# Loads, column sums, own-score turn and VectorE's order at the head of a graph-attention kernel, with row squares as one product

## What was changed

There are four parts.

- SyncE loads `wseqT` first, in two halves instead of four parts; the small loads `a_col` and `bias_f` are issued by ScalarE. The adjacency loads are issued after the first two reads of the own scores.
- The column sums of the value weights came from three VectorE additions. Now ScalarE sums the rows of the transposed weights while copying them (`accum_out`), VectorE puts each sum on a diagonal, and one matmul with the matrix of means spreads them.
- The own scores are turned right behind the scores of chunk 0, and ScalarE issues their store. VectorE's order is new: sums of squares are a function apart from the variances. GpSimd takes one power early (`pow_first`). TensorE gets `warm_up` matmuls, whose results are not used.
- The squares were three matmuls of 128 columns. Now one matmul of 256 columns multiplies the hi part by hi and lo side by side, and the diagonal is taken with an identity of twice the width, whose second half is 2.0. So lo.hi is counted as a second hi.lo.

```diff
         @block.sync
-            sp.dma_start(a_col[:, :], a_cols).then_inc(a_in, 16)
-            sp.dma_start(bias_f, rows[0:3:2].unsqueeze(0)).then_inc(bias_in, 16)
-            for m in range(K):
-                sp.dma_start(wseqT_f[:, m, :], w_seqT[:, m, :]).then_inc(wseqT_in[m], 16)
+            for half in range(2):
+                ms = slice(2 * half, 2 * half + 2)
+                sp.dma_start(wseqT_f[:, ms, :], w_seqT[:, ms, :]).then_inc(wseqT_in[half], 16)
...
-            for jb in range(JB):
+
+            sp.wait_ge(s1T_out, 16)
+            sp.wait_ge(xlo_done, 3)
+            for jb, heads in ((0, slice(0, 2)), (1, slice(2, 8))):
+                sp.dma_start(s1_rows[:, heads, :], s1T_dram[heads].partition_broadcast(P)).then_inc(s1_rows_in[jb], 16)
                 js = slice(TB * jb, TB * jb + TB)
                 sp.dma_start(adj_f[:, js, :], adjT[:, js, :]).then_inc(adj_in[jb], 16)
-
-
-            sp.wait_ge(s1T_evac, 1)
-            sp.dma_start(s1T_dram, s1T[0:H, :]).then_inc(s1T_out, 16)
-            sp.wait_ge(s1T_out, 16)
-            sp.wait_ge(xlo_done, 3)
-            for q, heads in ((0, slice(0, 2)), (1, slice(2, 8)), (4, slice(8, H))):
-                sp.dma_start(s1_rows[:, heads, :], s1T_dram[heads].partition_broadcast(P)).then_inc(s1_rows_in[q], 16)
+            sp.dma_start(s1_rows[:, 8:H, :], s1T_dram[8:H].partition_broadcast(P)).then_inc(s1_rows_in[4], 16)
...
         @block.gpsimd
+            pool.wait_ge(xhi_done, 2)
+            pool.tensor_tensor(pow_first[:, :], ones_mean[:, 0:CH], minus_half[:, :], ALU.pow)
...
         @block.tensor
+            def warm_up(n):
+
+                for _ in range(n):
+                    pe.matmul(ps[:, 3, :], ones_u8[:, :].bitcast(F8),
+                              ones_u8[:, :].bitcast(F8).unsqueeze(1).to_broadcast([P, K, P]), start=True, stop=True)
+
+            pe.wait_ge(consts_made, 6)
+            warm_up(8)
             pe.wait_ge(a_made, 4)
             for m in range(K):
-                pe.wait_ge(wseqT_lo_done, m + 1)
+                if m % 2 == 0:
+                    if m:
+                        warm_up(3)
+                    pe.wait_ge(wseqT_lo_done, m // 2 + 1)
...
             last.then_inc(wa_made, 1)
-            pe.wait_ge(consts_made, 6)
+            warm_up(2)
             pe.wait_ge(wa_copied, 1)
...
             last.then_inc(wa_mean_done, 1)
+            warm_up(4)
...
             def squares(i):
 
-                hi, lo = xT_hi[:, i], xT_lo[:, i]
+                if i >= 2:
+                    pe.wait_ge(square_step, CH * (i - 1))
...
-                            last = three(ps[:, i, part], hi[:, k, part], lo[:, k, part], hi[:, k, part], lo[:, k, part],
-                                         k == 0 and t == 0, k == K - 1, skip_group_check=True)
+                            last = pe.matmul(ps[:, 2 * (i % 2) + t // 2, t % 2 * 2 * P:(t % 2 + 1) * 2 * P],
+                                             xT_hi[:, i, k, part], xT_both[:, :, i, k, part],
+                                             start=(k == 0 and t % 2 == 0), stop=(k == K - 1), skip_group_check=True)
...
-            for i in range(2):
-                squares(i)
-                scores(i)
-            squares(2)
-
-            pe.wait_ge(s_evac, 1)
+            squares(0)
+            scores(0)
+            pe.wait_ge(w_diag_done, K)
+            pe.matmul(ps[:, 6, :], ones_mean[:, :], w_diag.rearrange("p m c -> p (m c)"), start=True, stop=True)\
+                .then_inc(wmean_done, 1)
+
+            pe.wait_ge(consts_made, 7)
+            pe.wait_ge(s1_scaled, 1)
             for a in range(A):
                 last = pe.transpose(ps[0:H, 7, a * P:(a + 1) * P], s1_own[:, a, :], ident[:, :])
             last.then_inc(s1_turned, 1)
-            scores(2)
-
-            pe.wait_ge(wsum_step, 3)
-            pe.matmul(ps[:, 6, :], ones_mean[:, :], wsum[:, 0, :], start=True, stop=True).then_inc(wmean_done, 1)
-            squares(3)
-            scores(3)
+            for i in range(1, NCH):
+                squares(i)
+                scores(i)
...
         @block.scalar
+            act.dma_start(a_col[:, :], a_cols).then_inc(a_in, 16)
+            act.dma_start(bias_f, rows[0:3:2].unsqueeze(0)).then_inc(bias_in, 16)
...
+            for half in range(2):
+                ms = slice(2 * half, 2 * half + 2)
+                act.wait_ge(wseqT_in[half], 16)
+                act.activation(wseqT_hi[:, ms], wseqT_f[:, ms], ACT.Copy, scale=WS).then_inc(wseqT_hi_done, 1)
             for m in range(K):
-                act.wait_ge(wseqT_in[m], 16)
-                act.activation(wseqT_hi[:, m], wseqT_f[:, m], ACT.Copy, scale=WS).then_inc(wseqT_hi_done, 1)
-            for i in range(NCH):
+                act.activation(w_spare[:, m], wseqT_f[:, m], ACT.Copy, accum_out=w_colsum[:, m:m + 1]).then_inc(w_summed, 1)
+            for i in range(3):
                 rows_hi(i)
 
             act.wait_ge(s1_turned, 1)
             act.activation(s1T[0:H, :], ps[0:H, 7, 0:OWN], ACT.Copy).then_inc(s1T_evac, 1)
+            act.wait_ge(s1T_evac, 1)
+            act.dma_start(s1T_dram, s1T[0:H, :]).then_inc(s1T_out, 16)
+            rows_hi(3)
+            value_weights_hi(0)
+            compare(4)
+            value_weights_hi(1)
             act.wait_ge(adj_in[0], 16)
             act.activation(mask_u8[:, 0:TB, :], adj_f[:, 0:TB], ACT.Copy, scale=NEG1).then_inc(mask_made, 1)
-            value_weights_hi(0)
-            value_weights_hi(1)
-            compare(6)
+            compare(2)
...
         @block.vector
-            def value_weight_sums():
+            def mean_diagonals():
+
+                dve.wait_ge(consts_made, 7)
+                for m in range(K):
+                    dve.wait_ge(w_summed, m + 1)
+                    dve.tensor_scalar(w_diag[:, m, :], ident[:, :], w_colsum[:, m:m + 1], None, ALU.mult)\
+                        .then_inc(w_diag_done, 1)
...
-            def variances(i):
+            def square_sums(i):
...
                 for t in range(CH):
-                    dve.scalar_tensor_tensor(diag[:, t, :], ps[:, i, t * P:(t + 1) * P], WS * WS / D, ident[:, :],
+                    dve.scalar_tensor_tensor(diag[:, t, :], ps[:, 2 * (i % 2) + t // 2, t % 2 * 2 * P:(t % 2 + 1) * 2 * P],
+                                             WS * WS / D, ident_wide.rearrange("p i c -> p (i c)"),
                                              ALU.mult, ALU.mult, accum_out=square_sum[:, CH * i + t:CH * i + t + 1])\
                         .then_inc(square_step, 1)
...
+            mean_diagonals()
+            square_sums(0)
+            variances(0)
             rows_lo(1)
-            variances(0)
+            scores_out(0)
             rows_lo(2)
-            scores_out(0)
-            variances(1)
-            value_weight_sums()
+            square_sums(1)
             rows_lo(3)
             centre_value_weights(0)
+            variances(1)
+            value_weights_lo(0)
+            square_sums(2)
+            centre_value_weights(1)
             scores_out(1)
-            centre_value_weights(1)
-            value_weights_lo(0)
             variances(2)
             value_weights_lo(1)
             scores_out(2)
+            square_sums(3)
             variances(3)
             compare(0, 0)
             scores_out(3)
```

More of the change, by code:

```diff
@@ L94, in gat_moe_kernel @@
         wseqT_hi, wseqT_lo = (view(region_g, 32768 + 4096 * i, F16, K, D) for i in range(2))
-        wsum = view(region_g, 40960, F32, 2, D)
+        w_spare = view(region_g, 49152, F32, K, D)
+        w_diag = view(region_g, 43008, F32, K, P)
         wa_f = view(region_g, 45056, F32, K, 2 * H)
         wa_c = view(region_g, 45568, F32, K, 2 * H)
-        diag = view(region_g, 46080, F32, CH, P)
+        diag = view(region_e, 0, F32, CH, 2 * P)
         adj_f = view(region_g, 49152, F32, T, OWN)
@@ L102, in gat_moe_kernel @@
         xT_lo = view(region_x, 16384, F16, NCH, K, CH * P)
+        xT_both = view(region_x, 0, F16, 2, NCH, K, CH * P)
         w_halves = [[view(region_a, 4096 * i + 2048 * half, F16, K, HW) for i in range(2)] for half in range(2)]
@@ L143, in gat_moe_kernel @@
         bias_f = view(region_s, 0, F32, 2, D)[0:1]
-        ident = sb("ident", [P, P], F32)
+        ident_wide = sb("ident_wide", [P, 2, P], F32)
+        ident = ident_wide[:, 0, :]
         ones_mean = sb("ones_mean", [P, P], F32)
@@ L163, in gat_moe_kernel @@
         norm_shift = sb("norm_shift", [P, A], F32)
+        w_colsum = sb("w_colsum", [P, K], F32)
+        pow_first = sb("pow_first", [P, CH], F32)
         square_sum = sb("square_sum", [P, T], F32)
@@ L211, in gat_moe_kernel @@
         adj_in = [sem(f"adj_in{jb}") for jb in range(JB)]
-        wseqT_in = [sem(f"wseqT_in{m}") for m in range(K)]
+        wseqT_in = [sem(f"wseqT_in{half}") for half in range(2)]
         consts_made, blocks_made, a_made = sem("consts_made"), sem("blocks_made"), sem("a_made")
```

(38 more changed lines are left out.)

## The computation

```python
x = x + gnn(_layernorm(x), adj, W_seq, a1, a2, W_out, b_out)    # x: (2048, 512), adj: (2048, 2048)
x = x + ffn(_layernorm(x)[None], ...)[0]                        # 8 experts, dff 2048

# gnn, 16 heads of 32 columns
seq = (x @ W_seq).reshape(N, H, DH)
score1 = jnp.einsum('nhd,d->hn', seq, a1)
score2 = jnp.einsum('nhd,d->hn', seq, a2)
scores = jax.nn.leaky_relu(score1[:, :, None] + score2[:, None, :], negative_slope=0.2)
attn = jax.nn.softmax(scores + (1.0 - adj)[None] * -65500.0, axis=-1)
hidden = jnp.einsum('hij,jhd->ihd', attn, seq).reshape(N, D)
return jax.nn.elu(hidden @ W_out + b_out)
```

## Where the time went without the edit

| | |
|---|---|
| time, median of 3 | 210.51 us (210.18 to 210.65) |
| the profiled execution | 210.93 us, span of its slowest core 209.2 us |
| busy of that span | PE 187.4 us, DVE 167.1, ACT 142.8, POOL 21.2 |
| PE busy in 10 to 18 / 18 to 26 / 26 to 34 us | 5.76 / 6.57 / 6.46 us |
| DVE busy in the same | 5.37 / 5.51 / 6.91 us |
| ACT busy in the same | 3.33 / 4.91 / 3.12 us |
| PE, DVE, ACT busy in 50 to 60 us | 10.00, 10.00, 8.56 us |
| PE, DVE, ACT busy in 90 to 130 us | 39.31, 39.66, 40.00 us |
| DMA in 10 to 26 us | 321 and 343 GB/s |

### One profiled run, no edit

The page is one execution under the profiler, slowest core; times in us unless marked ns, Lnnn a source line. Parts: engine busy times, 40 slices in busy tenths (PEclk is TensorE's granted clock), DMA queues, the critical chain, the costliest instruction groups (busy, mean ns, idle before and its releaser), DMA issues.

```text
span 209.2 us, 6719 instructions; the slowest of 8 cores (206.1 to 209.2 us)
## 1 busy us (share of the span) xinstructions
PE 187.4 (90%) x2938; PEld 161.7 (77%) x2938; DVE 167.1 (80%) x292; ACT 142.8 (68%) x284; POOL 21.2 (10%) x30
## 2 busy tenths in 40 slices
PE   0069797999999998999999989899999999999992
PEld 0059786988888887999989869775448988888850
DVE  1454979898999999999999999858856899990152
ACT  4353644798899999999999999491571996820002
POOL 3000340320000000000000000772410000000000
PEclk9999999999999999999999999999999999999999
DMA  2899993934111000211223235555992500000002
GB/s 32 228 334 329 337 324 69 329 113 132 53 50 53 0 0 17 59 46 46 77 81 96 61 94 114 120 160 161 296 331 96 201 3 0 5 0 0 3 0 100
DMA packets 8417, 23.80 MB, mean 114 GB/s; under 512 B 1202, under 2 KB 3266, under 8 KB 6852
## 3 DMA queue, kind: packets, MB, share of 16 engines
q1 hardware_dynamic: 8388, 23.37, 36.7%
HBM read 22.83 MB, written 0.54 MB: 112 GB/s over the span
## 4 chain that ended last, share of the span: by engine, by line
PE 53%; ACT 22%; DVE 9%; DMA 6%; issue 3%; POOL 2%; SPq 2%; DVEq 0%; POOLq 0%
ACT region_g L734 19%; PE ps L395 15%; PE ps L396 15%; PE ps L397 15%; DMA region_b<-in_xT 6%; PE ps L545 3%; DVE region_x L899 2%; PE ps L549 2%; PE ps L527 1%; POOL ln_r L370 1%; POOL ln_r L384 1%; ACT region_x L708 1%; PE ps L493 1%; SPq L287 1%; DVE region_g L909 1%
## 5 line engine op out<-in xcount | busy, mean ns | idle before, releaser
L734 ACT ACTIVATE region_g<-region_b,big_s 128x256 fp8e4<-128x256 f32 x202 | 82.5, 495 | 1.2 <-DMA region_b<-s1T_dram 1.2
L545 PEld LDWEIGHTS ps<-region_w,region_g 128*128 128x128 fp8e4 x768 | 36.9, 98 | 3.2 <-issue 3.1
L545 PE MATMUL ps<-region_w,region_g 128*128 128x66 f16 x768 | 37.5, 194 | 0.7 <-issue 0.7
L549 PE MATMUL ps<-region_w,mask_u 128*128 128x66 f16 x384 | 37.0, 193 | 1.0 <-issue 1.0
L395 PE MATMUL ps<-region_b,region_g 128*128 128x256 f16 (+1 forms) x144 | 36.0, 261 | 0.3 <-DVE region_b L1223 0.2
L396 PE MATMUL ps<-region_b,region_g 128*128 128x256 f16 (+1 forms) x144 | 36.0, 261 | 0.0
L397 PE MATMUL ps<-region_b,region_g 128*128 128x256 f16 (+1 forms) x144 | 36.0, 261 | 0.0
L396 PE MATMUL ps<-region_a,region_x 128*128 128x256 f16 x128 | 34.9, 273 | 0.0
L397 PE MATMUL ps<-region_a,region_x 128*128 128x256 f16 x128 | 34.9, 273 | 0.0
L395 PE MATMUL ps<-region_a,region_x 128*128 128x256 f16 x128 | 34.9, 273 | 0.0
L549 PEld LDWEIGHTS ps<-region_w,mask_u 128*128 128x128 fp8e4 x384 | 24.7, 97 | 1.1 <-issue 1.1
(11 more groups left out here) (174 smaller groups left out, 410.8 us busy)
## 6 DMA issues: line engine op xcount, KB each, us to landing
region_b<-in_xT SPq DMA_DIRECT2D x3, 1024.0 KB, 15.8
region_g<-in_adjT SPq DMA_DIRECT2D x2, 1024.0 KB, 23.2
region_x<-in_w SPq DMA_DIRECT2D x8, 256.0 KB, 3.1
region_s<-in_w SPq DMA_DIRECT2D x8, 256.0 KB, 4.3
region_s<-in_w SPq DMA_DIRECT2D x2, 1024.0 KB, 6.4
region_g<-in_w_seqT SPq DMA_DIRECT2D x4, 256.0 KB, 6.9
region_b<-in_xT SPq DMA_DIRECT2D x2, 512.0 KB, 9.8
region_g<-in_w_seq SPq DMA_DIRECT2D x1, 1024.0 KB, 20.2
```

What stands on the lines that cost most here:

```text
L545: pe.matmul(acc[:, hh * 2 * V1:(hh + 1) * 2 * V1], g_f8[:, 2 * q + hh, j, own], w[:, j, hh, part * 2 * V1:(part + 1) * 2 * V1], start=(fir ...
L549: last = pe.matmul(acc.rearrange("p (h k c) -> p h k c", k=2, c=V1)[:, :, 1, :], mask_f8[:, j, own], w[:, j, :, (2 * part + 1) * V1:(2 * p ...
L734: inst = act.activation(g_f8[:, 2 * q + hh, j, :], s1_rows[:, 2 * q + hh, :], ACT.Relu, bias=big_s2[:, j, 2 * q + hh:2 * q + hh + 1], scal ...
```

## Measured

The edit cost 1.9% of the run time.

The changed kernel takes 214.94 us in the median of 4 runs, the kernel before 210.58 us beside it: 1.0191 times as long, 95% interval 1.0149 to 1.0234. The change costs about 4 us. In one run of the changed kernel cores 6 and 7 ran at a lower granted clock (228.61 us); the medians in this document count such runs, the ratios and their intervals leave them out.

What follows compares the result with a forecast made beforehand. VectorE's head row was taken as the nearer limit: 1.6 + 0.7 + 2.0 + 1.0 - 1.6 = 3.7 us sooner, less 0.4 us for TensorE's wait and later joints. Forecast 207.2 us, range 205.0 to 209.2 us.

Steps and rivals of the forecast that it cites:

- The squares of chunk 0 move into VectorE's idle time ahead of the split of chunk 1: VectorE's head row: squares, about 1.6 us behind the chunk 1 split, would fill the 2.64 us idle before it; gain 1.6 us.
- The end moves with VectorE's greatest scores, and TensorE, earlier still, will wait there.: VectorE would reach the greatest scores 3.7 us sooner; 0.4 us taken off for TensorE waiting there and for later joints.
- TensorE's squares start at full rate.: TensorE in the head: squares lose a third of their columns and start at full rate; this frees little by itself.
- The big loads start 1.2 us sooner because the small ones leave SyncE's queue: Front of SyncE's queue: big loads would start about 1.2 us sooner, about 0.7 us of it reaching VectorE.
- The additions go, 2.0 us.: VectorE's head row: additions for the column sums disappear, 1.29 + 0.69 = 2.0 us gained.
- The products with the identity cost 0.13 us more each.: VectorE's head row: identity products double in width, estimated 0.13 us more each, a loss of 1.6 us for twelve.
- The idle time in front of the scores of chunks 0 and 2 shrinks by about 1 us.: VectorE's head row: two idle times of 0.9 us each would shrink by about 1 us in all.
- ScalarE's earlier compares are not the nearer limit.: ScalarE's compares: own scores' DRAM round trip begins some 5 us earlier, lifting one limit; VectorE is the nearer one.
- The way to the other side that the prediction named: ScalarE's four summing copies, about 0.65 us each, and two load issues delay x's split; time near 211.5 us.

## Afterwards

### Why the prediction was wrong

**The main cause.** The changed order makes VectorE wait. It used to split chunk 1 of x (to make its low float16 part) as soon as ScalarE had copied it, and took the sums of squares of chunk 0 afterwards. In the changed kernel the sums stand first, their squares aren't ready, and the split starts at 22.8 us instead of 18.7 us in the mean of the cores. All later head work of VectorE moves with it, the sums of squares of chunks 2 and 3 too, for which TensorE now waits before it makes values: its value products start at 38.6 us instead of 35.9, and its mask sums at 50.8 instead of 46.9. With the split alone put back in front the kernel took 213.33 us, against 215.71 us of the changed kernel and 211.48 us of the kernel before on the same chip: 2.4 of the 4.2 us in the medians, and 2.0 of 3.7 us by the ratios to the kernel before (1.0176 and 1.0081).

**The rest.** Putting back also the two small loads, the turn of the own scores and ScalarE's last split, and taking out the warm-ups, gave 211.42 us, the remaining 1.9 us. How it divides among these was not measured as time. In the head, the loads back alone moved the greatest scores, a mark of how far VectorE is, by 0.8 us, no warm-ups alone by 2.2 us, the later turn alone by 1.2 us. These shares can't be added up, since they move the same row of work as the split does.

Point by point:

- "The squares of chunk 0 move into VectorE's idle time ahead of the split of chunk 1", for 1.6 us. This is the step that failed. The idle time ahead of the split lasts only until x has landed and ScalarE has copied it. In the kernel before, on core 1, it lasted from 17.74 to 20.38 us, and the squares were finished at 19.94 us: 0.4 us of it was of use, and on the other cores nothing to 1.4 us; this stood in the trace. In the changed kernel the first sum came at 20.8 us in the mean, hardly earlier than before (21.0), so a wait of 3.03 us on core 3 went in front of the split instead of work. A move into a gap has two conditions, that the gap is there and that what is moved is ready by then; only the first was read from the rows.
- "The end moves with VectorE's greatest scores, and TensorE, earlier still, will wait there." This path was wrong too. In the kernel before TensorE did not wait for them at all: on core 1 it was busy without a gap from 36 to 50 us. In the changed kernel it waited some 0.1 us for them, but 1.7 to 2.4 us at two earlier places, for the sums of squares of chunks 2 and 3. These waits are new: the wider squares of all chunks share four PSUM banks with the values. The prediction had no term for them. With four parts of the change put back they were still there (0.7 to 1.9 us) and the time was that of the kernel before, so what they cost by themselves is open.
- "TensorE's squares start at full rate." They started at 1.2 GHz on every core. Nine warm-ups of 0.43 us each stood in front of them in the engine's order, and on six of the eight cores the rate rose only in the course of the squares: sixteen took 2.46 to 3.17 us there, 3.56 and 3.62 us on the other two. Without any warm-up they took 3.42 us in the mean instead of 2.91, but their sums started 2.1 us earlier.
- "The big loads start 1.2 us sooner because the small ones leave SyncE's queue", of which 0.7 us was to reach VectorE. The small load that VectorE needs first was then used at 5.6 to 8.0 us instead of 2.7, on ScalarE's queue with the big ones in flight, and ScalarE's and VectorE's first work stands behind the two. ScalarE's first split of x came 1.6 us later.
- "The additions go, 2.0 us." They went, but VectorE now puts the four sums on a diagonal, 0.87 us on core 3, and doubles the identity, 0.21 us; the sum had no term for these. On that core VectorE idles 3.03 us right behind the diagonals.
- "The products with the identity cost 0.13 us more each." They do: 0.34 us apart against 0.21. In the kernel before with the new squares alone, where all sixteen and not twelve stand in VectorE's row, the greatest scores came 2.2 us later; sixteen times 0.13 us is 2.1 us.
- "The idle time in front of the scores of chunks 0 and 2 shrinks by about 1 us." It stayed, 0.90 us each on core 3.
- "ScalarE's earlier compares are not the nearer limit." They started 2.2 us earlier (35.7 us in the mean instead of 37.9) and nothing came of it; this step held.
- The way to the other side that the prediction named, ScalarE's summing copies and load issues, was there in part: its first split of x came 1.6 us later. It was held for unlikely, and the order of VectorE was not among the dangers at all.

### What to carry to other kernels

Before an instruction is moved ahead of another on an engine that runs in order, compare when its own input is ready with when the other's is; if it is later, the move makes a wait out of work that was ready. When results are packed into fewer buffers, look at who now waits for a buffer to come free. Spare work for a slow clock belongs only where nothing waits behind it, and it has to be read on all cores whether the rate rose and what that saved: here 0.2 to 0.5 us for 3.9 us. A small load that gates the head keeps its place ahead of the big ones, even if it delays them by a microsecond. It may also keep the cores together: ahead of the big ones it was used at 2.7 us on every core, behind them at 5.6 to 8.0 us, and in the changed kernel with these loads alone put back the sums of squares started within 1.6 us of each other on the eight cores instead of 3.2. The slowest core makes the time.

### What the runs showed of the hardware that was not expected

**GpSimd's power waits for VectorE's split.** The same 128x4 power took 1.01 us with VectorE idle (the changed kernel with the split of chunk 1 put back in front) and 2.91 us when it began 0.24 us behind a VectorE split with two inputs in SBUF. In the kernel before it is 2.92 us, so some two thirds of what looked like the power's own length was the neighbour. It does not run slower, it waits for the split's end: on core 3 of the changed kernel the split ended at 26.42 us and the power at 27.29, 0.87 us later, and on all eight cores of both kernels the distance is 0.86 to 0.88 us. A later power that began 0.16 us ahead of such a split kept its 1.01 us:

```profile
37.04 1.01 POOL L376 TENSOR_TENSOR ln_r<-ln_v,minus_half 128x4 f32<-128x4 f32 x1 [9.75 <-DVE ln_v L955]
```

```profile
37.20 1.23 DVE L920 SCALAR_TENSOR_TENSOR region_a<-region_g,region_a 128x1024 f16<-128x1024 f32 x1 [0.30 <-ACT region_a L720]
```

The early power, meant to be a first use, took 1.27 us on core 3 and changed nothing: the next one still took 2.91 us. The Trainium skill, "GPSIMD Engine Reference", section 1, Specifications, says that GpSimd's SBUF interfaces are shared with VectorE, with contention where VectorE has two SBUF inputs; these rows agree, and give it a price here of 1.9 us.

**TensorE stayed at half rate through nearly unbroken work.** On core 3 of the changed kernel the first eight warm-ups ran from 1.68 to 4.87 us; then TensorE stood idle until 12.20 us, and the granted clock was 0.50 in 8 to 12 us. It was busy 3.80 and 4.00 of 4 us in 12 to 16 and 16 to 20 us, and the warm-ups of 512 columns stayed 0.43 us long each; the clock rose at about 21.4 us. The Trainium skill, "TensorE: Matmul & The Clock Gate", section "Wait — 56ns, not 53.3ns?", gives 426.7 ns from start to start for 512 columns at 1.2 GHz; the trace agrees. On core 1 the warm-ups have the same length, though the granted clock is recorded there as 1.00 from 12 to 24 us:

```profile
14.96 1.01 PE L409 MATMUL ps<-ones_u 128*128 128x512 fp8e4 x2
...
17.34 1.89 PE L409 MATMUL ps<-ones_u 128*128 128x512 fp8e4 x4
```

So the length of the matmuls tells more than the recorded clock in this stretch. Why the clock did not rise earlier is open.

**A load of 1 KB took 6.5 us.** On core 3, on ScalarE's queue, issued at 0.79 us, with SyncE's large loads in flight, `a_col` took 6.5 us to land; it was first used at 5.6 to 8.0 us, by core. In front of them on SyncE's queue it landed in 1.7 us and was used at 2.7 us on every core. Whether the queue or the place in the order made the difference, no run parts.
